# A fused second layer with a new order: normalisations under the inner layer's matmuls, transposes one unit later, own tables for the first steps and the end

### What does this kernel compute?

```python
x = x + xattn0(layernorm(x), side, ctx, ctx)      # 16 heads of 8, keys: 128 side + 120 context rows
x = x + ffn0(layernorm(x))                        # 8 experts, top 2, silu(a) * g, weights by softmax
x = x + xattn1(layernorm(x), ctx, ctx)            # 16 heads of 8, keys: 120 context rows
x = x + ffn1(layernorm(x))                        # adapter: 8 experts of rank 64, exact gelu, top 2
```

### What was edited?

Layer 0 keeps its order. In layer 1:

- Attention's statistics of group n+3 move to units 1 and 2, and both normalisations to (4,1), ahead of the hidden unit. In steps -3, -2, 2, 3 and 4 the statistics stand at (4,1) too; in steps -1, 0 and 1 they and the normalisations stand after all eight units.
- XT moves from (7,0) to (0,0) of the next step, QP from (0,0) to (1,0), KP from (1,0) to (2,1), FL from (2,1) to (3,1), FG 1 to 3 to (3,2), (4,0) and (4,2). `pick` is cut into five parts, and its index search moves to (4,1).
- The first steps: `x` of groups 0 and 1 is loaded during the expert phase; POOL waits for the last expert stores inside layer 1 and no longer at the end of its phase; the second gathers of a half wait for the first gathers of that half alone; the first gathers of a group come ahead of splits and deviation; the splits of group 1 move from POOL to DVE.
- The end: step 19 is gone, steps 16 and 17 have tables of their own, and the last group is stored in two halves. `xnT` and `gated` get two buffers, and the input buffers become six.

The diff, cut to its core:

```diff
@@ attention_layer
-    LAST_STEP = NG + 1 if first else NG + 3
+    LAST_STEP = NG + 1 if first else NG + 2
+        elif n == NG:
+            jobs = [
+                (0, 1, "FX", 0, -2), (1, 0, "OB", 1, -1), (1, 1, "FT", 0, -3), (2, 0, "AT", 0, -1), (2, 1, "FL", 0, -2),
...
+        elif n == NG + 1:
+            jobs = [
+                (0, 0, "FG", 0, -3), (0, 1, "FG", 1, -3), (1, 0, "FG", 2, -3), (1, 1, "FG", 3, -3), (3, 0, "FT", 0, -2),
+                (4, 0, "FG", 0, -2), (4, 1, "FY", 0, -3), (4, 2, "FG", 1, -2), (5, 0, "FG", 2, -2), (5, 1, "FY", 2, -3),
+                (5, 2, "FG", 3, -2), (6, 0, "FY", 0, -2), (7, 0, "FY", 2, -2),]
...
+            jobs = [
+                (0, 1, "FX", 0, -2), (0, 2, "MT", 2, 0), (1, 1, "OB", 1, -1), (1, 2, "FT", 0, -3), (2, 0, "AT", 0, -1),
+                (2, 1, "KP", 0, 3), (2, 2, "FG", 0, -3), (3, 0, "OP", 0, -1), (3, 1, "FL", 0, -2), (3, 2, "FG", 1, -3),
+                (4, 0, "FG", 2, -3), (4, 2, "FG", 3, -3), (5, 0, "FY", 0, -3), (5, 1, "MT", 0, 1), (5, 2, "FY", 2, -3),
+                (6, 0, "OB", 0, 0), (7, 0, "VP", 0, 1),]
+            jobs += [(2, 0, "XT", 0, 2), (3, 0, "QP", 0, 2)] if n == 0 else [(0, 0, "XT", 0, 2), (1, 0, "QP", 0, 2)]
@@ gpsimd
                 for b, k in [(b, k) for k in range(TOP) for b in range(GB)][first_one:last_one]:
+                    part = b // 2 if k == 0 else 2
+                    if k == 1 and b % 2 == 0:
+                        pool.wait_ge(gathered[b // 2][g4.par], (g4.pair + 1) * 2 * 16)
...
+                    if g.n == FIRST_STEP:
+                        for i in range(len(route.y_stored)):
+                            pool.wait_ge(route.y_stored[i], len(range(i, TILES, len(route.y_stored))) * 16)
...
-                    if 0 <= g3.n < 2:
-                        deviation()
-                    if later:
+                    gather(g + 4, 0, GB)
+                    if g2.exists and g2.n >= 2:
                         emptied(pool, g2, "QP")
...
-                    gather(g + 4, 0, GB)
-                    if g3.exists and g3.n > 0:
-                        wait(pool, q_split, g3.n)
+                    if g3.exists and g3.n >= 2:
+                        pool.wait_ge(q_split, g3.n)
                         emptied(pool, g3, "KP")
...
-                    if g3.n >= 2 and (g3.exists or go.exists):
+                    if g3.n >= 0 and (g3.exists or go.exists):
                         deviation()
                     gather(g + 4, GB, GB * TOP)
@@ vector
-                INPUT_STAGES = {(2, 0): (statistics, 0), (2, 1): (statistics, 1), (3, 0): (statistics, 2),
-                                (6, 0): (normalise, 0), (6, 1): (normalise, 1)}
...
+                figures = [(statistics, 3, part) for part in range(3)]
+                normed_x = [(normalise, 3, part) for part in range(2)]
+                normed_f = of(-1, adapter_normalise, 0, 1)
...
+                table = {
+                    (3, 0): of(-1, Adapter.statistics, 0), (3, 1): of(-2, Adapter.pick, 0),
+                    (4, 0): of(-1, Adapter.statistics, 1) + of(-2, Adapter.pick, 1),
+                    (4, 1): of(-1, Adapter.statistics, 2) + of(-2, Adapter.pick, 2),
...
+                if -1 <= n <= 1:
+                    table[8, 0] = figures + normed_x + normed_f
+                elif n < 5:
+                    table[4, 1] = figures + table[4, 1] + normed_x + normed_f
+                else:
+                    table.update({(1, 0): figures[0:1], (1, 1): figures[1:2], (2, 0): figures[2:3]})
+                    table[4, 1] = table[4, 1] + normed_x + normed_f
```

More of the change, by code:

```diff
@@ L20 @@
 FIRST_STEP = -4
-HIDDEN_UNIT = 5
-LOOP0 = 4
+NEARLY = 2
 ONE_ONE = 0x3F803F80
@@ L142, in job_group @@
[L142 to L167, removed]
-    for n in range(FIRST_STEP, LAST_STEP + 1):
[L169 to L175, removed]
+        unit = [
+            ("job", 0), ("scores", 0), ("max", 0), ("scores", 1), ("job", 1), ("max", 1), ("values", 0),
+            ("values", 1), ("scores", 2), ("max", 2), ("scores", 3), ("job", 2), ("max", 3),]
+    else:
+        unit = [
+            ("job", 0), ("scores", 0), ("max", 0), ("scores", 1), ("values", 0), ("job", 1), ("values", 1),
+            ("max", 1), ("job", 2),]
@@ new lines, in hidden_unit, with units_of @@
+    def hidden_unit(n):
+        return None if first else 3 if n == NG + 1 else 5
+    def units_of(n, u):
+        if u != hidden_unit(n):
+            return unit
+        if n == NG:
+            return [("hidden", 0), ("hidden", 1), ("hidden", 2), ("job", 0), ("job", 1), ("hidden", 3), ("max", 0), ("job", 2),
+                    ("max", 1)]
+        if n == NG + 1:
+            return [("max", 0), ("max", 1), ("hidden", 0), ("hidden", 1), ("hidden", 2), ("job", 0), ("hidden", 3), ("job", 1)]
+        return [("hidden", 0), ("hidden", 1), ("values", 0), ("hidden", 2), ("values", 1), ("job", 0), ("hidden", 3),
+                ("max", 0), ("job", 1), ("scores", 0), ("max", 1), ("scores", 1), ("job", 2)]
@@ L185, in attention_layer @@
         two = lambda f: [f(0), f(1)]
-        x_t = [sb(f"x{i}", [S, GB, D]) for i in range(NX)]
+        x_t = [sb(f"x{i}", [S, GB, D]) for i in range(NX)] if first else x_early + [
+            sb(f"x{i}", [S, GB, D]) for i in range(NEARLY, NX)]
         ctx_t = two(lambda p: sb(f"ctx{p}", [SC, GB, D])) if first else None
@@ L293, in load_x @@
                 if not first:
-                    wait(sp, gathered[0][q], gl.pair * GB * 16)
+                    for half in range(2):
+                        wait(sp, gathered[half][q], gl.pair * 2 * 16)
                 sp.dma_start(x_t[gl.n % NX][:], x_in[gl.n]).then_inc(x_loaded[q], 16)
@@ L422, in step @@
                         write_k(g3)
+                if not first and g_next.exists and g_next.n >= NX:
+                    load_x(g_next)
                 if g2.exists:
@@ L431, in _ @@
             for i in range(NO):
-                sp.wait_ge(stored[i], NG // NO * 16)
+                sp.wait_ge(stored[i], (NG // NO - (1 if not first and i == (NG - 1) % NO else 0)) * 16)
+            if not first:
+                for b in range(2):
+                    sp.wait_ge(last_stored[b], 16)
         @block.gpsimd
@@ L632, in step @@
                 for u in range(UPS):
-                    if not first and u == HIDDEN_UNIT and (g + -2).exists:
+                    if u == hidden_unit(g.n) and g.n <= NG and (g + -2).exists:
                         ad.gap_exponent(act, g + -2)
-                    for what, place in UNITS[u]:
+                    for what, place in units_of(g.n, u):
                         if what == "scores" and g.exists:
@@ L659, in step @@
                         nc.scalar.copy(o_sb[:], ps_o[:]).then_inc(o_read, 1)
+                if not first and g.n == NG:
+                    ad.gap_exponent(act, g + -1)
             run_steps(act, step, LAST_STEP)
@@ L833, in step @@
                         shift_parts(g1, u // 4)
+                    if not first and (g.n, u) == (-1, 1):
+                        split_first_group(g + 2)
                     if first and (g.n, u) == (NG, 4):
@@ L838, in step @@
                     split_first_group(g + 2)
+                if not first:
+                    between(g, UPS, 0)
             run_steps(dve, step, LAST_STEP)
```

198 lines of the change are left out of this document (108 added, 90 removed), and 12 rows, old and new, of the table jobs.

### What does the profiler show before the change?

The page is one execution under the profiler, slowest core; times in us unless marked ns, Lnnn a source line. Parts: engine busy times, 40 slices in busy tenths (PEclk is TensorE's granted clock), DMA queues, the critical chain, the costliest instruction groups (busy, mean ns, idle before and its releaser), DMA issues. The chain is left out here.

```text
span 1645.9 us, 44484 instructions
## 1 busy us (share of the span) xinstructions
PE 1363.5 (83%) x16421; PEld 1077.6 (65%) x16421; DVE 1064.4 (65%) x3278; ACT 870.8 (53%) x1600; POOL 961.1 (58%) x1076
## 2 busy tenths in 40 slices
PE   1689889898998897399999971388989988889997
PEld 0367677777776675399999970265666566656664
DVE  5778778878877774455555543367676667666653
ACT  1267567666666555266666641065555554555552
POOL 4457688888877666444454536787665565552100
PEclk9799999999999898599999995599998999899998
DMA  5677666656766524122222225676555555454200
GB/s 174 191 204 232 200 180 205 194 180 200 213 198 200 166 84 156 55 65 63 67 64 66 64 65 120 153 196 175 150 150 159 145 133 130 129 144 133 71 15 20
DMA packets 190903, 226.74 MB, mean 138 GB/s; under 512 B 38512, under 2 KB 164336, under 8 KB 183520
## 3 DMA queue, kind: packets, MB, share of 16 engines
q1 hardware_dynamic: 157696, 196.93, 39.9%
q0 software_dynamic: 26848, 25.91, 7.5%
q10 hardware_dynamic: 6144, 1.06, 0.4%
HBM read 139.96 MB, written 82.80 MB: 135 GB/s over the span
## 5 line engine op out<-in xcount | busy, mean ns | idle before, releaser
L756 DVE TENSOR_REDUCE L_neg_max<-L_ps_mx 128x2 f32<-128x496 f32 (+1 forms) x768 | 493.5, 660 | 198.4 <-PE L_ps_mx L923 195.2
L621 ACT ACTIVATE L_p<-L_ps_sc 120x512 f32<-120x512 f32 (+1 forms) x768 | 418.8, 597 | 242.8 <-PE L_ps_sc L902 237.1
L923 PE MATMUL L_ps_mx<-stack_k,stack_q 118*128 118x248 bf16 (+1 forms) x2048 | 304.9, 253 | 54.5 <-DMA stack_q<-L_q_rows 26.9
L902 PE MATMUL L_ps_sc<-stack_q,stack_k 122*120 122x128 bf16 (+1 forms) x3072 | 305.2, 224 | 4.1 <-ACT L_p L621 2.0
L902 PEld LDWEIGHTS L_ps_sc<-stack_q,stack_k 122*120 122x120 bf16 (+1 forms) x3072 | 244.1, 125 | 69.3 <-issue 48.4
L942 PE MATMUL L_ps_o<-L_p,L_v 120*18 120x128 f32 (+1 forms) x6144 | 247.5, 286 | 2.9 <-ACT L_o_sb L659 2.3
L463 POOL DMA_INDIRECT L_x<-routed_out,route_slots_all x128 | 200.5, 1567 | 45.9 <-issue 31.9
L923 PEld LDWEIGHTS L_ps_mx<-stack_k,stack_q 118*128 118x128 bf16 x2048 | 146.8, 101 | 121.8 <-issue 45.2
L942 PEld LDWEIGHTS L_ps_o<-L_p,L_v 120*18 120x18 f32 (+1 forms) x6144 | 145.1, 100 | 74.3 <-issue 41.8
L1500 DVE TENSOR_TENSOR M_hT<-M_act_a,M_ps_g 128x384 f32<-128x384 f32 x135 | 74.8, 554 | 127.4 <-ACT M_act_a L1460 120.5
L1408 POOL COPY M_w<-stack_q 128x384 f32 x135 | 69.5, 515 | 144.8 <-PE M_ps_y L1441 138.7
(11 more groups left out here) (196 smaller groups left out, 2252.7 us busy)
## 6 DMA issues: line engine op xcount, KB each, us to landing
L_q_rows<-L_q_parts_sb SPq DMA_DIRECT2D x192, 192.0 KB
stack_q<-L_q_rows SPq DMA_DIRECT2D x192, 192.0 KB
stack_k<-L_k_rows SPq DMA_DIRECT2D x96, 372.0 KB
stack_k<-L_k_rows SPq DMA_DIRECT2D x96, 180.0 KB
L_k_rows<-L_k_parts_sb SPq DMA_DIRECT2D x32, 372.0 KB
M_x<-routed_in SPq DMA_DIRECT2D x135, 66.0 KB, 1.9
routed_out<-M_y POOLq DMA_DIRECT2D x135, 64.0 KB
L_k_rows<-L_k_parts_sb SPq DMA_DIRECT2D x32, 180.0 KB
```

What stands on the lines that cost most here:

```text
L621: nc.scalar.activation(p_t[t][u % 2][:, quarter * 4 * S:(quarter + 1) * 4 * S], ps_sc[n % NSC][0:KEYS[t], :], ACT.Exp).then_inc(sc_read, 1)
L756: nc.vector.tensor_reduce(neg_max[:, b, kk * HPB:(kk + 1) * HPB], v, AX.X, ALU.max, negate=True).then_inc(max_read, 1)
L902: last = mm(ps_sc[n % NSC][0:KEYS[t], j * S:(j + 1) * S], k_st[p][:, b // 2, h, b % 2, k0:k0 + KEYS[t]], q_st[p][:, b // 2, h, b % 2], sta ...
L923: last = mm(ps_mx[i % NMX][:, j * NK:(j + 1) * NK], q_st[p][0:TERM_TOP, b // 2, h, b % 2], k_st[p][0:TERM_TOP, b // 2, h, b % 2], start=Tr ...
```

### What were the times without the change?

| | us |
|---|---|
| median of 3 runs | 1644.06 (1643.47 to 1644.27) |
| the profiled execution, its own time | 1647.58 |
| its span, first to last instruction | 1645.9 |
| PE busy, share of the span | 1363.5, 83% |
| DVE / ACT / POOL busy | 1064.4 / 870.8 / 961.1 |
| mean granted TensorE clock | 0.917 of full |

### Faster or slower?

The edit saved 1.2% of the run time.

The changed kernel takes 1628.4 us (median of 4 runs, 1617.9 to 1632.3). Against the kernel before, run in turns on one chip, the ratio is 0.9879, 95% interval 0.9832 to 0.9926: 20 us of 1644 gained (12 to 28), where 37.5 were forecast. The ratio's time, 1624, lies just inside the range of 1582 to 1626 (its own interval, 1616 to 1632, reaches over the end), the median just outside. The profiled execution took 1631.74, its span 1630.0.

A forecast was written before the change was run, and what follows sets the result against it. PE was taken to bound the full steps and POOL the first steps, with a low clock in the tail. Gains of 22 (first steps), 11.5 (full steps) and 4 (tail) made 37.5 us: 1606.5 us, range 1582 to 1626.

The forecast's parts named there:

- Full steps, the wait: Ten full steps: XT's and FG 3's waits go, FY waits 2.2 us a step; 340.6 against 361.0, 20.4 before the clock.
- if DVE comes late to the maximum: Full steps: the upper case for FY's wait for the last F_gated, 3.5 us instead of 2.2.
- Full steps, the clock: Five of ten full steps have a half-clock stretch costing 1.8 us each, 9 us, leaving the full steps 11.5 us gained.
- Rival B: Full steps: the clock falls in every step, 10 x 2.6 = 26 us eat the 20.4; 1624 us, chance 0.13.
- First steps: Start of layer 1, bound by POOL: 4.0 + 19.1 + 7.0 - 8 = 22 us gained (15 to 27).
- The barrier and the loads: Start of layer 1: the first gather comes at 982.5 instead of 986.51, 4.0 us gained (2.5 to 7.3).
- POOL's waits behind the statistics: Steps -1, 0 and 1: POOL's deviation waits for statistics behind the whole step, 8 us lost (3 to 15).
- the splits: First steps: two splits of group 1 leave POOL for DVE, 3.5 us each, 7.0 us gained.
- Rival C: Steps -1 to 1: query rows' way through memory or the maxima bound them; start gives 8 instead of 22; 1620, chance 0.08.
- Tail: End of layer 1: step 19 goes and the last group's gates stand beside other matmuls, 4 us gained (1 to 10).
- A: Full steps: the wait at FY doesn't arise and the clock stays up, ten steps take 312; 1569 us, chance 0.09.
- D: Normalisations of (4,1) are held by POOL's gathers, 12.6 us more a step over 13 steps; about 1770 us, chance 0.05.

The follow-up runs named there:

- the early FG: The changed kernel with the last FG of a full step one place earlier, (4,1) instead of (4,2): 1588.97 us, and 1583.16 us when run again.
- both normalisations back: The changed kernel with attention's and the adapter's normalisations behind the hidden matmuls again, in steps 5 to 15: 1598.75 us, ratio 0.9716 to the kernel before.
- statistics alone: The changed kernel with the statistics of steps -1 to 1 at (4,1) instead of behind the step: 1627.65 us, ratio 0.9852 to the kernel before.
- the last version: the early FG plus statistics of steps -1 to 1 at (4,1), of 3 and 4 at (3,0), and x loads of groups 2 to 5 earlier: 1576.20 us.

### Why was the prediction right in direction and too high?

*Full steps, the wait.* The working took DVE from the start of the hidden matmuls as maximum 0.6, then the chain, 6.1 to FY. The chain was right: from the aggregation (1301.92) to FY (1307.44) are 5.52 us, forecast 5.5. The 0.6 was wrong: DVE reaches the aggregation 1.52 after the start of the hidden matmuls (1300.40), because `F_gated` 2, a maximum, the statistics and the gap stand ahead of its last maximum. That is the end "if DVE comes late to the maximum", put at 3.5 and not taken; it was 3.3. What PE does besides was put a little high (34.25 less both waits is 30.6, not 31.2), so a step at full clock is 34.25 where 33.8 was forecast, 4.5 us in ten. The working says that PE waits for two things only; the view of the earlier trace rows has a third, which stayed in the 31.2:

```profile
PE L_misc L869 <- ACT F_xnT L1653: 3.2, 9, 0.4
```

*Full steps, the clock.* Five of ten steps at 1.8 was too few: seven fall, and 357.4 less 342.5 less the 2.6 of statistics is 12.3 against 9. Some 1.4 of that is more wait at FY (37.1 against 33.1 and the 2.6), the other 11 are matmuls at the lower clock (316.99 busy against ten times 30.6). Before, seven steps fell too, so the change left their number where it was, though not their depth: the lowest step mean went from 0.87 to 0.91. Rival B named the right mechanism and came nearest in number, 1624, but its "every step" did not happen. By the Trainium skill, "TensorE: Matmul & The Clock Gate", Part 1, the low level is the default and activity releases it; the traces agree in so far as the falls came with the wait: seven of ten steps in each of seven executions with it, none in the two of the early FG without it, and in one execution only the steps that kept it (3 and 4 against 5 to 12, with both normalisations back).

*Steps 13 to 15* were costed at nothing, the one step of the working that was left out. The last `F_gated` stands behind the adapter's normalisation there too, FY waits 2.4, 2.4 and 1.1 us, and with the clock behind it they lose 7.1. The early FG alone brings them to 78.1.

*First steps.* POOL gained 11.0 at the deviation of step 2 (1138.25 to 1127.24), where 22 were forecast. The barrier and the loads gave 3.3 (forecast 4.0), less the 0.8 of the later store; POOL's waits behind the statistics were 14.3 in three times (3.60, 2.75, 7.93), taken as 8 with 15 as the bound. Those two make 7.8 of the missing 11. The other three were not taken apart: POOL waited 1.04 for a load, and the splits proved worth some 4.7 and not 7.0. On PE's side the wait for `L_xn` from the last store to step 3 fell only from 53.2 us to 43.3. Rival C's wait exists, 9.4 us at the maxima for the query rows from memory, but did not hold the gain to 8. The argument against C, that PE waits for nothing else in the earlier trace rows, misread them. That view also has:

```profile
PE L_ps_mx L923 <- DVE L_neg_max L756: 15.6, 7, 13.3
...
PE L_misc L869 <- DMA L_srcT<-in_ctx_t: 10.1, 1, 10.1
```

In the changed kernel's start these two are 4.9 and 7.0.

*Tail.* 6.6 for 4, inside its bounds; the mean clock went from 0.79 to 0.87. How much is the new order and how much the clock was not tried.

*The total.* Three stretches came out below the forecast, by 8.3, 7.9 and 7.1 us, and the tail 2.6 above it. The direction came from the sum. That the ratio's time is still inside the range did not: the range was drawn wide enough to take in Rival B's 1624.

*Rivals A and D.* D didn't come: no normalisation was held for a gather. A, "no wait and the clock stays up", put at 1569, is what one job's place makes of this change: 1583 to 1589, with 32.05 a step for its 31.2 and less at the start.

### What carries over to other kernels?

When work is moved ahead in an engine's queue, look which product of that engine another engine wants next, and put that product first; here one product's place cost 44 us, where the whole change gained 20. Count the moved chain from where the queue really stands at that time, by its rows, and add the case that the engine comes late as the likely one. Where one wait is taken away and the time stays, read what waits next before judging the edit: statistics alone gave next to nothing, statistics with the loads behind them 8 us or more. And look in the rows whether an edit reached the steps that it was meant for: two edits here left steps 3 and 4 as they were, and only the timeline of such a step tells that from a theory that fails there.

### What did the runs show of the hardware that was not expected?

The clock behind a wait isn't set by the wait's length alone: FY after a wait of 2.29 us ran in 2.02 in one step and in 3.60 in another of the same execution, and the wait of 3.3 left three steps of ten at 1.00 in each of seven executions, the same three in five of them. Shortening the wait from 3.3 to 2.3 in eight steps left five of the eight below 1.00, as before; without it, none of ten was in two executions and one (step 4, at 0.95) in that of the last version. Full steps at full clock agree within 0.1 us between executions, while the parts ahead of layer 1, which the change and the edits hardly touch, do not: the last expert store came at 971.1 to 981.6 us in thirteen executions. Of the 8.6 us between the spans of the changed kernel's two profiled executions 8.4 stand there, and 7.9 of the 10.7 between those of the early FG. That is the reason to measure a stretch from a point of its own execution.
